# Six unread TensorE products in the waits of the last batch's end

## The edit

TensorE gets six more products, each `ident` times the first 512 columns of `h`, written into the first half of `ps_a`. Nothing reads them. Three stand ahead of the last `turn_f`, one ahead of the last `route` and two ahead of the last `expert`. They wait for no semaphore and raise none. ScalarE has copied the last attention sums out of `ps_a` before the first of them, since `values` waits for that.

```diff
+        def spin(count):
+
+            for i in range(count):
+                pe.matmul(half(ps_a, 0), ident[:, :], half(h, 0), start=True, stop=True)
+
...
         av(B - 1, 7)
         values(B - 1)
         expert(B - 2)
+        spin(3)
         turn_f(B - 1)
+        spin(1)
         route(B - 1)
+        spin(2)
         expert(B - 1)
```

## What the kernel has to compute

```python
x = layernorm(h)                                  # attention
q, k, v = x @ Wq.T + bq, x @ Wk.T + bk, x @ Wv.T + bv
attn = softmax(q @ k.T / scale, axis=queries)
h = h + attn @ v
x = layernorm(h)                                  # one expert of 16 for each batch
scores = softmax(mean(x, axis=tokens) @ Wg + bg)
idx = argmax(scores); gate = scores[idx]
h = h + gate * (x @ We[idx] + be[idx])
```

## Baseline

| | before |
|---|---|
| median of three runs | 756.16 us (756.09 to 757.95) |
| the profiled execution | 755.68 us, span 753.9 us |
| mean granted TensorE clock | 0.973 of full |
| TensorE products busy | 677.8 us, 90% of the span |
| VectorE busy | 518.4 us, 69% |
| ScalarE busy | 410.3 us, 54% |
| TensorE's share of the chain that ended last | 78% |

### Its profile

One profiled execution on the slowest core, in us unless ns is written; L12 is line 12 of the kernel. 1 busy time (PEld: TensorE's weight loads), 2 busy tenths in 40 slices (PEclk: granted clock), 3 DMA queues, 4 the chain that ended last, 5 costly groups with the idle time before them and its releaser, 6 DMA issues.

```text
span 753.9 us, 15200 instructions
## 1 busy us (share of the span) xinstructions
PE 677.8 (90%) x5080; PEld 502.2 (67%) x5080; DVE 518.4 (69%) x1493; ACT 410.3 (54%) x850; POOL 274.4 (36%) x309
## 2 busy tenths in 40 slices
PE   2788999999999998729999999899999999999984
PEld 1556666666666666519999998646666666666654
DVE  2266787777777777565657657468797987978644
ACT  3557777778777775523343643334454535445342
POOL 1111333334333433343666655542451624424020
PEclk9999999999999999858999999999999999999997
DMA  7300000000000000034432221210012020000001
GB/s 214 108 5 5 18 19 19 19 19 19 19 19 18 20 18 23 12 88 113 147 108 74 78 73 48 81 56 2 21 36 57 0 57 1 28 29 1 29 0 57
DMA packets 51028, 33.16 MB, mean 44 GB/s; under 512 B 14468, under 2 KB 47480, under 8 KB 50712
## 3 DMA queue, kind: packets, MB, share of 16 engines
q1 hardware_dynamic: 45372, 22.35, 11.0%
q0 software_dynamic: 4416, 9.09, 3.4%
q10 hardware_dynamic: 1164, 0.76, 0.4%
HBM read 18.90 MB, written 14.72 MB: 45 GB/s over the span
## 4 chain that ended last, share of the span: by engine, by line
PE 78%; DVE 10%; issue 3%; ACT 3%; POOL 2%; DMA 2%; ACTq 0%; POOLq 0%; DVEq 0%; SPq 0%
PE p_ps_a L1540 13%; PE ps_y L1137 9%; PE p_ps_r L493 5%; PE p_ps_s L482 4%; PE p_ps_s L1527 4%; PE p_ps_s L1529 4%; PE p_ps_s L1528 4%; DVE p_prob L806 3%; PE p_ps_r L498 3%; PE ps_h L1127 2%; PE ps_h L1128 2%; PE ps_h L1129 2%; PE p_ps_m L537 2%; PE p_ps_m L431 2%; DVE p_stat L792 2%
## 5 line engine op out<-in xcount | busy, mean ns | idle before, releaser
L1664 ACT ACTIVATE p_prob<-p_ps_s,p_top_n 128x1024 f32<-128x1024 f32 x64 | 71.4, 1116 | 130.2 <-DVE p_top_n L1745 130.2
L1540 PE MATMUL p_ps_a<-p_prob,p_xs 128*128 128x512 f32 x256 | 121.4, 596 | 1.7 <-DVE p_xs L1753 1.7
L1745 DVE TENSOR_REDUCE p_top_n<-p_ps_s 128x1 f32<-128x1024 f32 x64 | 78.0, 1218 | 26.1 <-PE p_ps_s L1529 25.4
L1100 POOL DMA_INDIRECT yt_dram<-y_sb,to x74 | 72.2, 975 | 61.6 <-DVE y_sb L1248 44.6
L806 DVE TENSOR_TENSOR p_prob<-p_ps_s,p_causal 128x1024 f32<-128x1024 f32 x64 | 78.0, 1219 | 12.2 <-PE p_ps_s L482 12.2
L376 POOL DMA_INDIRECT xs_dram<-p_send,p_row_i x64 | 62.7, 980 | 39.8 <-ACT p_send L773 18.9
L1137 PE MATMUL ps_y<-w,hid 128*128 x592 | 72.1, 275 | 0.5 <-DVE y_sb L1248 0.5
L1540 PEld LDWEIGHTS p_ps_a<-p_prob,p_xs 128*128 128x128 f32 x256 | 45.1, 190 | 38.9 <-issue 36.8
L1527 PE MATMUL p_ps_s<-p_x_hi,p_k_hi 128*128 128x512 f32 x128 | 67.5, 527 | 3.0 <-ACT p_prob L1664 2.4
L385 POOL TENSOR_TENSOR p_x_lo<-p_xnT,p_x_hi 128x512 fp32r<-128x512 f32 x16 | 20.5, 1280 | 135.6 <-ACT p_xnT L662 135.6
L1137 PEld LDWEIGHTS ps_y<-w,hid 128*128 128x128 f32 x592 | 69.2, 192 | 0.7 <-issue 0.7
(11 more groups left out here) (275 smaller groups left out, 1616.4 us busy)
## 6 DMA issues: line engine op xcount, KB each, us to landing
xe<-xs_dram SPq DMA_DIRECT2D x37, 129.0 KB, 2.2
out<-p_o_sb SPq DMA_DIRECT2D x16, 256.0 KB, 2.4
p_back<-yt_dram SPq DMA_DIRECT2D x7, 512.0 KB, 4.6
w<-in_L_ffn_w SPq DMA_DIRECT2D x12, 256.0 KB, 5.3
yt_dram<-y_sb,to POOLq DMA_INDIRECT x74
xs_dram<-p_send,p_row_i POOLq DMA_INDIRECT x64, 2.4
we<-in_L_ffn_We SPq DMA_DIRECT2D x4, 256.0 KB, 3.0
be<-in_L_ffn_be SPq DMA_DIRECT2D x1, 1024.0 KB, 5.6
```

The costliest lines, as they stand in the source:

```text
L1100: pool.indirect_dma_start(out=m.yt_dram, in_=y_sb[(j - 1) % NY][:, s, :], in_offset=None, out_offset=bass.IndirectOffsetOnAxis(ap=to[(j - ...
L1540: mm = pe.matmul(half(ps_a, hf), xs[i][:, :], half(prob[i], hf), start=(kt == 0), stop=(kt == TPB - 1))
L1664: act.activation(prob[(8 * u + kt) % NP][:, :], ps_s[kt % 2][:, :], ACT.Exp, bias=top_n[:, kt:kt + 1], accum_out=sum_s[:, kt:kt + 1]).then ...
L1745: dve.tensor_reduce(top_n[:, kt:kt + 1], ps_s[kt % 2][:, :], AXX, ALU.max, negate=True).then_inc(S["top"], 1)
```

## On the chip

About level: a run takes 0.28% less time than it did.

| | before | after |
|---|---|---|
| median, 16 runs each | 757.83 us (755.96 to 760.42) | 755.19 us (753.94 to 757.28) |
| ratio after/before | | 0.9972, 95% interval 0.9960 to 0.9985 |
| the profiled execution | 755.68 us, span 753.9 us | 754.95 us, span 753.1 us |
| mean granted TensorE clock | 0.973 | 0.979 |

By the ratio, the kernel became faster by 0.28%, which is 2.1 us, with an interval of 0.15 to 0.40%. The means of the two sixteens lie 2.19 us apart and the medians 2.64, which is inside the interval too. The three runs that the forecast stood on had a median of 756.16 us. Sixteen runs of the same kernel have 757.83, so the first three were low.

What follows compares the result with a forecast made beforehand. The last batch's tail was taken as one serial chain across VectorE, ScalarE and TensorE, every TensorE product counting in full. Savings of 1.66, 0.38 and 0.55, together 2.6 us off 756.2, gave 753.6 us, range 752.9 to 755.3.

Steps and rivals of the forecast that it cites:

- the granted clock of TensorE in the tail: Last batch's tail: the clock falls to 0.74 in the 3.45 us wait; with six products added it stays at 2.4 GHz.
- the sum's terms: Last batch's tail: savings of 1.66 us for the expert product, 0.38 for routing, 0.55 for the transposes, together 2.6 us.
- a gain of more than 0.3%: Whole kernel: the outcome of a time below 753.9 us, given a chance of 0.60.
- the band of no more than 0.3%: Whole kernel: the outcome of a time within 0.3% of before, given a chance of 0.30.
- The last expert product was put at a gain of 1.66 us: Last batch: the expert product goes from 3.62 us to the 1.96 of the batch before.
- the routing product was put at 0.38: Last batch: the routing product goes from 0.74 us to 0.36, saving 0.38 us.
- the transposes were put at 0.55: Last batch: eight transposes, 1.94 us against twice 0.63, save 0.68; 0.55 kept, as the second four wait for VectorE.
- Each of the three waits was said to be filled without delay: Tail waits: 2.6 us of products fit in 3.45, 0.86 in 1.30, 1.7 in 1.88, the last barely.
- gaps of over a microsecond in the stretch before did not lower the clock: Stretch before the tail: gaps this long left the clock up, so the longest idle left, about 0.9 us, should too.

## Afterwards

### Why the forecast was right in its mechanism and too high in its size

**The main cause is the granted clock of TensorE in the tail, as forecast.** The tail is the last batch's end, from the start of the expert product of the batch before (batch 6) to the end of VectorE's last output. In it the last transposes, the routing product and the last expert product follow each other, each behind a wait for VectorE or ScalarE. Before, TensorE stood idle for 3.45 us ahead of the transposes, the clock fell from 2.4 to 1.2 GHz, and the three groups ran at half speed, all but the very end of the last. With the six unread products the clock stays at 1.00, and the last expert product takes 2.05 us instead of 3.62. The tail is 2.39 us shorter in the profiles, 13.28 for 15.67. With the same six instructions cut to sixteen columns it took 15.75 us and the expert product 3.73: the presence of instructions does nothing, the busy time does it.

**The step that failed is the size of the sum's terms, each of them a little too high.** The forecast added up 2.6 us, or 0.34%, from what the three groups would take at the full clock, and gave a chance of 0.60 to a gain of more than 0.3%. Measured were 0.28%, inside the band of no more than 0.3%, which had been given 0.30. The last expert product was put at a gain of 1.66 us and gave 1.57 (2.05 us, not the 1.96 of the batch before); the routing product was put at 0.38 and gave 0.28 (it takes 0.46 us here, not the 0.36 that it takes in the middle of the phase); the transposes were put at 0.55 and gave 0.53. That makes 2.38 us. Why the same product takes 0.09 or 0.10 us more in the tail at the full clock is open. The interval of the measured gain, 0.15 to 0.40%, reaches to both sides of 0.3%, so the runs don't settle on which side it lies, and the difference of 2.38 to the 2.1 us of the ratio is inside it. A forecast of 2.6 us that lies 0.3 us from a boundary of 2.3 us should have split its chances more evenly.

**The level, where luck helped.** The time of 753.6 us was worked out from a median of three runs, 756.16. Sixteen runs gave 757.83, and the changed kernel 755.19. That is inside the forecast range of 752.9 to 755.3 by 0.11 us only. The range had no allowance for a base from three runs, when the sixteen of the kernel before spread over 4.5 us. From 757.83 the same 2.6 us would have given 755.2.

**Each of the three waits was said to be filled without delay: right.** In the profile the last two products end 0.13 us ahead of the expert product, and the offset of the expert's weights is loaded beside them, 0.97 us from the value to the first product as before. With four in that place the tail grew by 1.33 us.

**A premise failed as well: "gaps of over a microsecond in the stretch before did not lower the clock".** It was read from one profile. Behind that very stretch of batch 6, waits of 1.70 and 0.37 us with four transposes between, the clock fell in four of the seven profiles that have it, at a price of 1.7 us. With only the three products ahead of the last transposes, the clock fell 0.9 us into the wait for the routing product, the tail kept 0.41 us of the gain, and the kernel's time stood at a ratio of 0.9997 (0.9982 to 1.0011). So it's not one long wait that must be filled: a row of short ones can lose the clock as well. That the premise did no harm to the forecast is in part luck, since the change fills all three waits and leaves none above 0.87 us.

**Which products bring what.** With the three ahead of the transposes left out, the clock fell and was back ahead of the routing product, and the tail took 13.78 us: 1.89 of the 2.39 us. Four of ten runs of that kernel were 1.8 to 2.9 us slower than the profiled one, so it may not always go so well. With only the two ahead of the last expert product the tail took 16.13 us in the profile: they ran at half clock, made the expert product 1.38 us late, and the clock was back only in the middle of it. Three of its ten runs took 755.04 to 755.82 us all the same, less than any of the 13 runs of before beside them. The last expert product is the largest piece of the gain, 1.57 us, and filling the wait right ahead of it was not enough in the profiled run: there TensorE had to be busy from the transposes on.

The Trainium skill's page "TensorE: Matmul & The Clock Gate" (section "Part 1: The HAM clock gate (the "warmup" mystery)") says that the point at which the clock changes differs from run to run of the same kernel, as the chip's look at activity isn't tied to the kernel's start. The traces agree: with the same waits in batch 6, the clock fell in four profiles of seven. The same page of the Trainium skill ("Why this matters for your kernels") puts drops in mid-kernel down to long idle gaps between bursts of products. Here, with only the three products ahead of the transposes, the clock fell behind idle of 0.88, 0.15 and 0.93 us (the last counted up to the fall), with bursts of 0.63 us between, and the measurement decides.

**What stays open** is whether the tail keeps its clock in every run of the changed kernel. In all three profiles that have the six products in their places (the changed kernel, the one with four ahead of the expert product, the one with a product more in batch 6) it is 1.00 to the end of the last expert product. The mean clocks of the other runs speak for it too. The 44 runs of before that stand beside the experiments lie in groups at 0.973 (21 runs), 0.970 or 0.971 (10) and 0.968 (13). The 16 of after lie at 0.978 or 0.979 (9), 0.977 (5) and 0.974 (2). Each group is 0.006 or 0.007 higher, and the half clock from 739.74 to 749.99 us that the change removes is worth 10.25 x 0.5 / 754 = 0.0068. The medians of the groups differ by 2.4, 2.1 and 1.8 us. A run of after that had lost the clock for as long as that would be at 0.973 or below, and there is none; a shorter loss in the tail isn't excluded for the seven runs at 0.977 and 0.974. The profiles show two places ahead of the tail that make such groups. The fall behind batch 6's waits costs 1.7 us. A stretch at half clock between 311 and 349 us is 34.1 us long in three profiles and 30.7 in five, and a run that had it long and nothing else took 753.98 us among four of 753.81 to 754.16. The profile with four products ahead of the expert product had both places low, a mean of 0.975, and the tail at 1.00. So a low mean needs no loss in the tail, but which of the places was low in each unprofiled run is not known.

### What to carry to other kernels

Where a serial tail leaves TensorE idle between small products, read the granted clock window by window and compare equal products inside and ahead of it: 3.62 against 1.96 us is the prize. Fill every wait of the chain up to the costliest product, above all those right ahead of it, and fit each filler to its wait, since one that reaches past it costs nearly its whole length (two more products made the expert product 1.43 us later and are 1.72 long) and one that comes after the clock has fallen takes twice as long. Two such products took 3.67 us. Don't infer from one profile that a gap is harmless, or that a filler helps: look at several runs, and at the mean clock of each. A low mean says that the clock was lost somewhere, and only windows say where and whether it cost anything.

### What the runs showed of the hardware

- The same idle pattern, 1.70 us, four transposes, 0.37 us, lowered the clock in four of seven profiles of kernels that don't differ ahead of it. From these transposes to the expert product of batch 6 it took 12.40 to 12.42 us in the three without a fall and 14.10 to 14.12 in the four with one. That alone is 1.7 us, more than half of what this change brings.
- The clock's return took very different times. With the three products ahead of the transposes left out, products ran back to back from 742.71 us and it was back at about 745.6, 2.9 us later; with only the two ahead of the expert product they ran back to back from 746.13 and it was back at about 751.7, 5.6 us later.
- A f32 product of 128x512 that nobody reads takes 0.86 us at the full clock (two more in the same place made the group 1.72 us longer) and about 1.8 at half (3.67 for two).
- The load of the expert's offset takes 0.97 us from the offset to the first product, with TensorE's queue empty or with two products in it.
